# Column-tiled head sums, a mask on GpSimd and per-tile position tables in a flow-attention and local-attention kernel

### What does this kernel compute?

```
q, k = sigmoid(q), sigmoid(k)
sink   = n / sum_d((q + eps) * (cumsum(k) + eps))          # n = position + 1
source = n / sum_d((k + eps) * (cumsum(q) + eps))
cons_sink   = sum_d((q + eps) * (cumsum(k * source) + eps)) / n
cons_source = sum_d((k + eps) * (cumsum(q * sink) + eps)) / n
comp = exp(cons_source) / cumsum(exp(cons_source)) * n
out  = causal_dot_product(q * sink / n, k, v * comp) * sigmoid(cons_sink)
x1   = out @ Wo + bo
...
q, k = l2norm(q) * q_scale, l2norm(k) * k_scale            # in each layer
q = q * cos * scale + rotate_half(q) * sin * scale         # k with 1 / scale
```

### What does the change do?

- Head sums: the 0/1 matrix is now the stationary operand, 32 columns wide, and each feature group writes its own 32 rows of PSUM. Results lie head by head, so the transposes and their copy go; reciprocals and factors run on 128x128 or 64x128 tiles. Only the second set's k half keeps the old form.
- Spreading: 8 matmuls of 128 columns and full 128 rows for the middle and 4 for the back, in place of 6 of 256 columns and 48 rows.
- The second sequence's scores go out of PSUM by a ScalarE copy and are masked by GpSimd in SBUF; the first's stay with VectorE. TensorE's order of stages changes with it.
- The epsilon of the variance is added from a tile, in place of an immediate.
- New constants are loaded at the start: a spread matrix of 512 KB (144 KB before), 32 KB of row selectors, 1,096 KB of counts.
- Position tables stay raw and are loaded once; GpSimd scales one tile's 128x256 per tile and layer.
- The split of the first layer's weights runs one step earlier; the normalisation of the last tile is computed in the layers' beginning, and the wait for the stores of x1 stands there too.

```diff
-            def head_sums(t, i, bank, ready, made):
-                pe.wait_ge(S[ready], t + 1)
+            def row_sums(i, groups, bank):
                 for b in range(B):
-                    for g in range(2 * DC):
-                        n = (b * 2 * DC + g) * G
-                        mm = nc.tensor.matmul(psum[:, bank, n:n + G], prod[:, i, g, b, :], head_sum, start=True, stop=True)
-                mm.then_inc(S[made], 1)
+                    for g in groups:
+                        mm = nc.tensor.matmul(psum[g * RG:(g + 1) * RG, bank, 0:P], rows_of[:, b, :], prod[:, i, g, b, :],
+                                              start=(b == 0), stop=(b == B - 1), skip_group_check=True)
+                return mm
+            def sums2(t):
+                pe.wait_ge(S["prod2"], t + 1)
+                row_sums(1, range(DC), 6)
                 for b in range(B):
-                    mm = nc.tensor.transpose(psum[0:3 * FH, 4, b * P:(b + 1) * P], nums[:, b].rearrange("p a h -> p (a h)"), ident[:])
-                mm.then_inc(S["rT_ps"], 1)
+                    for c in range(DC):
+                        n = P + (b * DC + c) * G
+                        mm = nc.tensor.matmul(psum[:, 6, n:n + G], prod[:, 1, DC + c, b, :], head_sum, start=True, stop=True)
+                mm.then_inc(S["sums2"], 1)
+            def spread_stage():
+                for g in range(2 * DC):
+                    for b in range(B):
+                        n = (g % 2) * NP + b * P
+                        mm = nc.tensor.matmul(psum[:, 4 + g // 2, n:n + P], spread[:, g, b, :], recip_n[:], start=True, stop=True)
...
                 if back:
+                    act.wait_ge(S["st_ps"], 2 * u + 1)
+                    act.wait_ge(S["o_ps"], 2 * u)
+                    nc.scalar.copy(st[:, 1].rearrange("p r n -> p (r n)"), psum[:, 0:4, :].rearrange("p r n -> p (r n)")).then_inc(S["st_copied"], 1)
...
+                    pool.wait_ge(S["st_copied"], u + 1)
+                    masked = st[:, 1].rearrange("p r (k i) -> p (r k) i", k=4)
+                    nc.gpsimd.tensor_tensor(masked, masked, tri.rearrange("p (o i) -> p o i", o=1).broadcast_to((P, 16, P)), ALU.mult).then_inc(S["st_kept1"], 1)
...
+                    nc.vector.reciprocal(recip[:, t % 2], psum[:, 4, 0:P]).then_inc(S["recip1"], 1)
...
-    def scale_tables(self, dve, n):
-        dve.wait_ge(self.in_tab, 16 * 7 * n)
-        for k in range(4):
-            tb = self.tab[:, :, k, :]
-            self.nc.vector.tensor_tensor(tb, tb, self.qks[:, k:k + 1, :].broadcast_to((P, self.nt, DH)), ALU.mult).then_inc(self.tab_ready, 1)
-        dve.wait_ge(self.tab_ready, 4 * n)
+    def scale_tile(self, pool, l, t):
+        g = l * self.nt + t
+        pool.wait_ge(self.in_tab, 16 * (1 + 6 * self.depth))
+        self.nc.gpsimd.tensor_tensor(self.tile_tab[:, g % 2].rearrange("p k d -> p (k d)"), self.tab[:, t].rearrange("p k d -> p (k d)"),
+                                     self.qks[:, l].rearrange("p k d -> p (k d)"), ALU.mult).then_inc(self.tab_ready, 1)
```

More of the change, by code:

```diff
@@ L34 @@
 FD = D // FH
+RG = 32
 FLOW_EPS = 1e-6
@@ L78, in flow_masks, with head_rows, count_rows @@
     return np.concatenate([tri, head_sum, block, odd, np.ones((P, P), np.float32)], axis=1)
+def head_rows():
+    f = np.arange(P)
+    j = np.arange(RG)
+    out = [(j[None, :] // (P // FD) % B == b) & (j[None, :] % (P // FD) == f[:, None] // FD) for b in range(B)]
+    return np.stack(out, axis=1).astype(np.float32)
 def head_spread():
-    out = np.zeros((3 * FH, 3 * DC, P), np.float32)
-    for a in range(3):
-        for c in range(DC):
+    out = np.zeros((P, 2 * DC, B, P), np.float32)
+    for g in range(2 * DC):
+        for b in range(B):
             for f in range(P):
-                out[a * FH + c * (P // FD) + f // FD, a * DC + c, f] = 1
+                out[g * RG + b * (P // FD) + f // FD, g, b, f] = 1
     return out
+def count_rows(nt):
+    n = np.arange(P, dtype=np.float32) + 1
+    first = np.broadcast_to(np.arange(nt, dtype=np.float32)[None, :] * P, (P, nt))
+    inv = 1 / (np.arange(nt * P, dtype=np.float32) + 1)
+    return np.concatenate([np.broadcast_to(n, (P, P)), first, np.broadcast_to(inv, (P, nt * P))], axis=1).astype(np.float32)
 def counts(nt):
@@ L110, in __init__ @@
         self.tab = sb("tab", [P, nt, 4, DH])
-        self.qks = sb("qks", [P, 4, DH])
+        self.qks = sb("qks", [P, depth, 4, DH])
+        self.tile_tab = sb("tile_tab", [P, 2, 4, DH])
         self.ident = sb("ident", [P, P])
         self.mask = sb("mask", [P, 3, 256])
+        self.x1 = sb("x1", [P, B, D])
+        self.x1_stats = sb("x1_stats", [P, B, 6])
+        self.x1_mv = sb("x1_mv", [P, B, 2])
+        self.x1_col = sb("x1_col", [P, 7, B])
+        self.out_sent, self.x1_done, self.out_x1, self.last_const, self.last_moments, self.last_scales, self.last_normed = (
+            ctx.enter_context(nc.semaphore(n)) for n in ("out_sent", "x1_done", "out_x1", "last_const", "last_moments", "last_scales", "last_normed"))
         self.in_wqkv, self.in_tab, self.in_mask, self.wqkv_high, self.wqkv_ready, self.tab_ready = (
@@ L123, in load_wqkv, with load_tab @@
         sp.dma_start(self.raw[:], src).then_inc(self.in_wqkv, 16)
-    def load_tab(self, sp, l):
+    def load_tab(self, sp):
         sp.dma_start(self.tab[:], self.w["tables"].rearrange("(t p) k d -> p t k d", p=P)).then_inc(self.in_tab, 16)
[L127 to L131, removed]
+        for l in range(self.depth):
+            for n, s in ((0, "q_scale"), (1, "k_scale")):
+                row = self.w[s][bass.ds(l, 1)]
+                sp.dma_start(self.qks[:, l, n], row.partition_broadcast(P)).then_inc(self.in_tab, 16)
+                sp.dma_start(self.qks[:, l, 2 + n, 0:HALF], row[:, HALF:DH].partition_broadcast(P)).then_inc(self.in_tab, 16)
+                sp.dma_start(self.qks[:, l, 2 + n, HALF:DH], row[:, 0:HALF].partition_broadcast(P)).then_inc(self.in_tab, 16)
@@ new lines, in last_constants, with last_statistics @@
+    def last_constants(self):
+        for n, c in ((0, -0.5), (1, LN_EPS), (2, 0.0)):
+            self.nc.gpsimd.memset(self.x1_col[:, n], c).then_inc(self.last_const, 1)
+    def last_statistics(self, dve):
+        dve.wait_ge(self.last_const, 3)
+        dve.wait_ge(self.x1_done, self.nt)
+        for b in range(B):
+            a = self.nc.vector.bn_stats(self.x1_stats[:, b], self.x1[:, b])
+        a.then_inc(self.last_moments, 1)
+        dve.wait_ge(self.last_moments, 1)
+        for b in range(B):
+            a = self.nc.vector.bn_aggr(self.x1_mv[:, b], self.x1_stats[:, b])
+        a.then_inc(self.last_moments, 1)
+        dve.wait_ge(self.last_moments, 2)
+        self.nc.vector.tensor_tensor(self.x1_col[:, 3], self.x1_mv[:, :, 1], self.x1_col[:, 1], ALU.add).then_inc(self.last_moments, 1)
@@ new lines, in last_factors @@
+    def last_factors(self, pool):
+        half, zero, ve, rstd, mr, off = (self.x1_col[:, n] for n in (0, 2, 3, 4, 5, 6))
+        pool.wait_ge(self.last_const, 3)
+        pool.wait_ge(self.last_moments, 3)
+        self.nc.gpsimd.tensor_tensor(rstd, ve, half, ALU.pow).then_inc(self.last_scales, 1)
+        pool.wait_ge(self.last_scales, 1)
+        self.nc.gpsimd.tensor_tensor(mr, self.x1_mv[:, :, 0], rstd, ALU.mult).then_inc(self.last_scales, 1)
+        pool.wait_ge(self.last_scales, 2)
+        self.nc.gpsimd.tensor_tensor(off, zero, mr, ALU.subtract).then_inc(self.last_scales, 1)
@@ L133, in split_high, with last_apply @@
+    def last_apply(self, act, x):
+        act.wait_ge(self.last_scales, 3)
+        for b in range(B):
+            a = self.nc.scalar.activation(x[:, b, self.nt - 1, :], self.x1[:, b], ACT.Identity, bias=self.x1_col[:, 6, b:b + 1], scale=self.x1_col[:, 4, b:b + 1])
+        a.then_inc(self.last_normed, 1)
     def split_high(self, act, n):
@@ L204, in flow_block @@
         prod = sb("prod", [P, 2, 2 * DC, B, P])
[L205 to L212, removed]
+        recip = sb("recip", [P, 2, P])
+        recip_n = sb("recip_n", [P, P])
+        fac = sb("fac", [P, P])
+        cons_q = sb("cons_q", [2 * RG, P])
+        cons_k = sb("cons_k", [P, B, FH])
+        alloc = sb("alloc", [2 * RG, P])
         fac_spread = sb("fac_spread", [P, DC, B, P])
@@ L300, in hT_stage, with qk_stage @@
                 mm.then_inc(S["hT_ps"], 1)
-            def qk_stage(half):
-                for g in range(DC * half, DC * half + DC):
+            def qk_stage():
+                for g in range(2 * DC):
                     n = 0
@@ L309, in qk_stage @@
                             n += 1
-                if half == 1:
-                    mm.then_inc(S["qk_ps"], 1)
+                mm.then_inc(S["qk_ps"], 1)
             def v_stage(t):
@@ new lines, in spread_stage, with fac_stage @@
+            def spread_stage():
+                for g in range(2 * DC):
+                    for b in range(B):
+                        n = (g % 2) * NP + b * P
```

(121 more changed lines are left out.)

144 lines of the change are left out of this document (65 added, 79 removed).

### What did one profiled run look like?

The page is one execution under the profiler, slowest core; times in us unless marked ns, Lnnn a source line. Parts: engine busy times, 40 slices in busy tenths (PEclk is TensorE's granted clock), DMA queues, the critical chain, the costliest instruction groups (busy, mean ns, idle before and its releaser), DMA issues.

```text
span 1826.2 us, 36408 instructions
## 1 busy us (share of the span) xinstructions
PE 1727.3 (95%) x13690; PEld 1472.8 (81%) x13690; DVE 1369.2 (75%) x3581; ACT 958.8 (53%) x2122; POOL 514.5 (28%) x511
## 2 busy tenths in 40 slices
PE   5999999966999999999999989999999999999997
PEld 4888888855888888888888878888888888888875
DVE  4799999864777777777777787777777777777772
ACT  2444444422556655566555555556655566555551
POOL 1233333221222233222322222222233323332221
PEclk8899999966899999999999999999999999999998
DMA  5200000001100000000000011100000000000000
GB/s 157 73 13 16 16 13 13 13 19 56 38 5 4 4 4 4 5 4 4 4 4 5 5 53 46 56 16 16 15 16 16 17 22 15 16 16 16 22 16 25
DMA packets 46192, 40.14 MB, mean 22 GB/s; under 512 B 11261, under 2 KB 44049, under 8 KB 46017
## 3 DMA queue, kind: packets, MB, share of 16 engines
q1 hardware_dynamic: 44928, 36.76, 6.5%
q10 hardware_dynamic: 1088, 1.05, 0.2%
HBM read 25.22 MB, written 8.39 MB: 18 GB/s over the span
## 4 chain that ended last, share of the span: by engine, by line
PE 62%; DVE 8%; issue 5%; ACT 1%; POOL 1%; DMA 0%; POOLq 0%; DVEq 0%; SPq 0%
PE psum L1123 12%; PE psum L1201 12%; PE psum L1211 10%; PE psum L1149 7%; PE psum L1177 6%; PE psum L1184 6%; PE psum L1156 3%; PE psum L1163 2%; PE psum L1139 2%; DVE t L1508 1%; DVE t L1509 1%; DVE kT L1537 1%; DVE r_wide L1572 1%; DVE hid L1615 1%; ACT gate L1418 1%
## 5 line engine op out<-in xcount | busy, mean ns | idle before, releaser
L1390 ACT ACTIVATE probs<-probs,nmax,rn 128x256 f32<-128x256 f32 x512 | 300.4, 588 | 137.2 <-DVE nmax L1557 137.2
L1730 POOL TENSOR_TENSOR rn<-ss,mhalf 128x8 f32<-128x8 f32 x64 | 162.6, 2540 | 713.0 <-DVE ss L1522 713.0
L1123 PE MATMUL psum<-wqkv,hT 128*128 128x512 f32 x1152 | 306.3, 412 | 4.5 <-DVE hT L1488 4.5
L1201 PE MATMUL psum<-h2T,w 128*128 128x256 f32 (+1 forms) x2112 | 284.9, 289 | 1.4 <-DVE h2T L1609 1.4
L1201 PEld LDWEIGHTS psum<-h2T,w 128*128 128x128 f32 (+1 forms) x2112 | 261.0, 188 | 8.6 <-issue 5.3
L1123 PEld LDWEIGHTS psum<-wqkv,hT 128*128 128x128 f32 x1152 | 212.1, 193 | 57.3 <-issue 10.3
L1549 DVE CUSTOM_DVE_ANT_0 probs<-psum,mask 128x256 f32<-128x256 f32 x512 | 195.7, 420 | 44.8 <-PE psum L1149 44.8
L1615 DVE SCALAR_TENSOR_TENSOR hid<-psum,b,gate 128x256 f32<-128x256 f32 x192 | 92.5, 482 | 167.8 <-ACT gate L1418 167.8
L1418 ACT ACTIVATE gate<-psum,b 128x256 f32<-128x256 f32 x192 | 91.3, 475 | 197.7 <-PE psum L1201 188.2
L1211 PE MATMUL psum<-w,hid 128*128 128x256 f32 (+1 forms) x768 | 194.0, 397 | 1.2 <-DVE hid L1615 1.2
L1211 PEld LDWEIGHTS psum<-w,hid 128*128 128x128 f32 (+1 forms) x768 | 136.2, 190 | 57.1 <-issue 42.1
(11 more groups left out here) (153 smaller groups left out, 3164.6 us busy)
## 6 DMA issues: line engine op xcount, KB each, us to landing
raw<-in_wqkv SPq DMA_DIRECT2D x3, 1536.0 KB, 6.7
x<-in_x SPq DMA_DIRECT2D x32, 128.0 KB, 2.0
tab<-in_tables SPq DMA_DIRECT2D x2, 2048.0 KB, 9.9
x_scratch<-f_x SPq DMA_DIRECT2D x16, 256.0 KB, 2.1
x1t<-x_scratch SPq DMA_DIRECT2D x16, 256.0 KB, 4.0
out<-x SPq DMA_DIRECT2D x16, 256.0 KB, 3.7
hs<-x SPq DMA_DIRECT2D x64, 63.5 KB
raw<-in_w SPq DMA_DIRECT2D x4, 640.0 KB, 5.7
```

What stands on the lines that cost most here:

```text
L1123: mm = nc.tensor.matmul(psum[:, bank, :], hT[:, b, a, c, 1 - c:1 - c + P], wqkv[:, m, c, j * INNER:(j + 1) * INNER], start=(n == 0), stop= ...
L1201: mm = nc.tensor.matmul(psum[0:n, UP_BANK[r], g * 256:(g + 1) * 256], w1[:, m, c, f0:f0 + n], h2T[:, a, c, :], start=(k == 0), stop=(k == 5))
L1390: a = nc.scalar.activation(one, one, ACT.Exp, bias=nmax[:, h:h + 1], scale=rn[:, b, h:h + 1], accum_out=psm[:, h:h + 1])
L1730: nc.gpsimd.tensor_tensor(rn[:, b, HEADS:2 * HEADS], ss[:, b, HEADS:2 * HEADS], mhalf[:, 0:HEADS], ALU.pow).then_inc(rnorm_k, 1)
```

### What were the times without the change?

| What | Value |
|---|---|
| Median of three runs | 1830.9 us |
| Profiled execution, and its span | 1828.05 us, 1826.2 us |
| Busy over the span: TensorE matmul, VectorE, ScalarE, GpSimd | 95%, 75%, 53%, 28% |
| Stretch 160.00 to 182.60 us (flow, granted clock 1.00), busy: TensorE, VectorE, ScalarE, GpSimd | 22.19, 21.14, 10.88, 8.36 us of 22.60 |
| Stretch 0 to 45.70 us, busy: TensorE, VectorE; DMA | 23.83, 21.43 us; 157 GB/s |
| Stretch 365.00 to 411.00 us (end of flow), TensorE busy; granted clock | 31.24 us of 46.00; 0.69 |
| GpSimd multiply of 128x512 (L802), one flow tile | 1.06 us |
| ScalarE copy of 128x512 out of PSUM (L543) | 0.59 us |
| VectorE reciprocal of 128x64 (L747), of 128x32 (L673) | 0.56 us, 0.35 us |
| Table scaling (L149) near the layers' boundary (1055 to 1130 us) | 4.6 us, 4 instructions |
| Load of the tables; load of a layer's first weights | 2048 KB in 9.9 us; 1536 KB in 6.7 us |

### What was predicted before the run?

The prediction took TensorE and VectorE together to bound the flow steps, so only relieving both would help. Its terms, 21 + 6 + 3 + 3 - 5 = 28 us, gave 1803 us, range 1786 to 1822 us.

### What happened to the run time?

Change in run time: +1.4%.

The changed kernel takes 1861.85 us (median of four runs, 1858.15 to 1863.77) against 1833.8 us for the kernel before on the same chip (median of four runs, a fourth beside the three that gave 1830.9). The ratio is 1.0145, with a 95% interval of 1.0111 to 1.018: slower by some 28 us, where 28 us less had been forecast.

What follows compares the result with a forecast made beforehand.

Steps and rivals of the forecast that it cites:

- The mask moves to ScalarE and GpSimd, which have room.: Flow steps: copy and mask, about 2.4 and 4.2 us, should end before the values that need them; no cost counted.
- The 1.4 us a step from shorter sums and one mask less: Flow steps: relieving both TensorE and VectorE shortens the 21.5-us step by 1.4 us, about 21 us over some 15 steps.
- 6 us from the split and the tables: Flow stage's end: 6 us back of TensorE's 7.15-us wait for VectorE, which was splitting weights and scaling tables.
- 3 us from the last normalisation: Flow stage's end: the last normalisation, from 404.22 to 407.92 us, leaves the chain, gaining 3 us.
- 3 us at the layers' boundary: Boundary of the layers: 3 of the 4.6 us of table scaling are gained.
- 5 us for the larger constants: Kernel start: 1.5 MB more constants ahead of the first step cost 5 us likely, 9.5 us at worst.
- The strongest way to end slower: Flow steps: TensorE waits for GpSimd's mask or row-wise reciprocal, 2.5 us on 15 steps, about 1845 us; slower by over 0.5%: 0.07.

### Why was the prediction wrong?

The main cause: the mask moved to GpSimd holds VectorE up while it runs. Its 4.51 us, on tensors in SBUF, fall on VectorE's addition of the epsilon to 128x2 numbers, which lasts 4.24 us in place of 0.18 in twelve flow steps, and the mean step grew from 21.92 to 25.04 us. TensorE's q and k matmuls wait behind that addition, and run at a lower granted clock after the wait. With the mask left out and all else as changed, the kernel took 1794.15 us, 68 us less than with it, and the step 20.66 us.

- **"The mask moves to ScalarE and GpSimd, which have room."** This step failed: the sum put the mask on GpSimd at nothing, and with it the kernel took 68 us more than without. The busy shares did show room on GpSimd (8.36 of 22.60 us), and the mask did end about 8 us before the values read it. But room on an engine isn't room at what it shares with another. With GpSimd kept as long by a power of few numbers (4.47 us), the addition took 0.16 us under it and the step 20.72 us; so it was the two engines' streaming of SBUF at once that cost, and not GpSimd's time (the power differs from the mask in operation and in bytes; which of the two counts wasn't tested). With the mask cut into four instructions VectorE got in between them, but its scan and its carry met later parts, its products the next GpSimd instruction, and the kernel stayed at 1864.63 us. "SBUF — State Buffer" of the Trainium skill, section "SBUF: two separate sides", calls the port pair that the two engines share "an **exclusive lock**, not a bandwidth split". The mask's trace agrees (4.24 us for a 0.18-us addition); the power's doesn't show such a lock (0.16 us for the same addition).
- **The sign was in the trace before.** The kernel before had the same wait the other way round, GpSimd behind VectorE. Its timeline, a scan on VectorE and a subtraction of 128x2 on GpSimd that takes 0.20 us elsewhere:

```profile
212.55 2.38 DVE L626 TENSOR_TENSOR_SCAN f_cum<-f_gate,f_zero,f_wtd 128x1032 f32<-128x1032 f32 x1
...
212.86 2.07 POOL L793 TENSOR_TENSOR f_off<-f_zero,f_mr 128x2 f32<-128x2 f32 x1
```

  Both end at 214.93 us. I had read past the 2.07 us.
- **The 1.4 us a step from shorter sums and one mask less.** The forecast started from a step of 21.5 us, one at full clock. With the mask left out the step was 20.66 us at a granted clock of 1.00; the steps before that were granted 1.00 took 21.48 us, so 0.8 us were gained. The means, 21.92 and 20.66 us, differ by 1.26 us, because four of the 13 steps before took 22.6 to 23.0 us at 0.92 to 0.93. The shorter sums came (1.85 to 0.65 us for a set); VectorE, though, which was to lose 1.9 us a step (2.28 less 0.4), lost 0.6 (20.1 to 19.5), for the bias addition on GpSimd still held the epsilon up (1.18 us in place of 0.18).
- **The knock-on on TensorE wasn't in the sum.** TensorE waited 4.02 us while VectorE was held. In the 1.80 us behind such a wait the granted clock was 0.50, the 1.2-GHz level, and over the steps it was 0.91 (1.00 with the mask left out). In the step shown the q and k matmuls start 10.78 us behind the state addition, 8.07 with the mask left out, and take 4.40 in place of 3.11 us: 2.7 and 1.3 us, which make the 3.9 us between the two steps (24.58 and 20.66). In steps of 25.8 to 26.1 us these matmuls take 5.49 us.
- **6 us from the split and the tables, 3 us from the last normalisation, at the flow stage's end.** Near: the last two steps took 7.1 us less, which also holds the shorter sums and the mask's hold, and 3.2 us less passed behind them.
- **3 us at the layers' boundary.** The boundary gave 5.7 us, but the prediction left out the price of what replaced it. GpSimd's scaling of a tile's tables (0.72 us) stands behind its bias addition and holds up a 0.29-us copy on VectorE, to 1.24 to 1.35 us in nearly every tile; the tiles lose 13.8 us together. With that scaling cut to four columns the kernel took 1846.31 us, 15.5 us less, and the tiles' loss was gone.
- **5 us for the larger constants.** Too dear: TensorE's first projection (128x256 by 12 matmuls) started at 15.12 us in place of 12.40, 2.7 us later, of which 0.4 us was left at the first state addition.
- **The strongest way to end slower, 2.5 us a step by TensorE's wait for the mask or the reciprocal.** The size was near (3.1 us) by luck, the mechanism another: nobody waited for the mask's result.
- **With both masks on VectorE** the new order is no gain either: masking on VectorE again, behind the ScalarE copy, took 1844.95 us, 23.9 us a step. VectorE is busy for 21.5 us of it (20.1 before the change), 0.8 of them the epsilon held by the bias addition, and in most steps the output matmuls take 3.0 to 3.6 us in place of 1.97 at a lower granted clock. That these two make up the whole difference was not tested.

### What carries over to other kernels?

Before moving elementwise work from VectorE to GpSimd, look in the trace for short instructions of either engine that last as long as a long one of the other: such pairs did not overlap here, and moved work comes back as waiting, at GpSimd's slower rate (4.51 us here for what VectorE did in 2.28). What reads PSUM on VectorE did overlap, and so did a power of few numbers on GpSimd. A replacement spread over all tiles has a price per tile: 0.72 us on an engine with room cost more over 32 tiles than the boundary saved.

### What did the runs show of the hardware?

- The wait doesn't need two SBUF tensors on VectorE's side. The addition of an immediate to 128x2 numbers waited 4.25 us for the mask, and the float32 copy of 128x256 lasted 1.24 to 1.35 us in most tiles of the layers, 0.29 alone.
- What did not wait: in the last step VectorE's own mask, which reads PSUM, took 2.29 us inside GpSimd's 4.53-us mask; and the moments' sums of 128x256 in SBUF (0.75 us for two) and their aggregation (0.25 us) ran at their usual length beside a 1.06-us GpSimd multiply of 128x512.
- Whose turn comes next was not the same everywhere. With the mask in four parts, which took 6.97 us, VectorE got in between parts. In the layers, a copy that began during GpSimd's bias addition (0.72 us) waited for the table scaling behind it too, 1.27 us in all.
- Not every GpSimd instruction on SBUF tensors holds VectorE up for its length: under a 4.47-us power of 128x26 numbers a scan with two SBUF inputs took 2.37 us, as alone. The power isn't free of the wait itself: one of 128x2, 0.71 us elsewhere, took 1.15 us where it began inside a VectorE product, in the kernel with the mask in four parts.
- Four matmuls of 32 columns on four row groups of PSUM run side by side: their starts lie within 0.02 us, and 16 such instructions on four groups took 0.65 us, 8 on two groups 0.63 us; the old form took 1.85 us for 16.
